# Low-rank products and the first two feed-forward batches placed among the last two correlation batches

## The chip, the cores and the metric

The kernel runs on one core of a Trainium2 chip. The metric is the device time of one execution in microseconds (us), the median of several runs. The engines named below are TensorE (PE in the rows; PEld is its weight load), VectorE (DVE), ScalarE (ACT), GpSimd (POOL) and SyncE (SP, which here only issues DMAs). Each engine works through its own list of instructions in order; semaphores tie the lists together.

## The reference, cut to what matters

The model is a two-layer decoder on x of 8 batches x 128 tokens x 512 features. Layer 0 is a state-space mixer, then an autocorrelation attention against a context, then a quantised linear layer with a low-rank addition; each is followed by a residual sum and a layer norm. Layer 1 (a phasor network, grouped-query attention and a routed low-rank layer) comes after it.

```
x = layernorm(x + mixer(x))                         # stage 0 of the norms
x = layernorm(x + autocorrelation(x, ctx, ctx))     # stage 1
x = layernorm(x + ffn(x))                           # stage 2
# autocorrelation, each batch and feature column:
corr = ifft(fft(q) * conj(fft(k)));  w, idx = top_k(corr, 9);  w = softmax(w)
out[t] = sum_i w_i * v[min(idx_i + t, 127)]
# ffn: w = (qweight - zeros) * scales by groups of 64;  y = x @ (w + lora_B @ lora_A / 16).T + bias
```

The weight of the feed-forward is the same for all 8 batches, and it does not depend on x.

## The kernel before, in words

Everything is written out by hand: each engine has one function with its list of instructions (`@block.tensor`, `@block.scalar`, `@block.gpsimd`, `@block.vector`, `@block.sync`), and the order in that function is the order in the engine's queue. `then_inc(S.name, 1)` raises a semaphore when an instruction ends, `wait_ge(S.name, n)` holds the engine until it has the value n. There is no planner. PSUM has 8 banks of 512 fp32 columns, and each stage says by number which bank it uses.

The correlation stage goes batch by batch (b = 0 to 7). On TensorE a batch is `spectra` (three Fourier products, L627 to L630), `correlate` (eight products in bank 3, L638 and L639), `turn_weights` (four transposes, L655), `weights` (two products of the turned weights, L661 and L662), `values` (L648, L649) and `aggregate` (four products in bank 7, L669). An fp32 product of 512 columns runs as two matmul instructions. Between them VectorE forms the spectrum product (`spectra`, L1741), takes the nine largest of each column and their weights (`topk`, L1749 to L1774; it raises `wn_done`, for which `turn_weights` waits), multiplies weight and value spectra (`products`, L1784 and L1785) and does the two halves of the layer norms: `ln_a` (sum L1573, statistics L1575 to L1577) and `ln_b` (L1581). GpSimd has the power -1/2 between the two halves (`rstd`, L1321), the 7 doubling rounds of a table for the later phasor network (`table_round`, L1434 to L1439) and the bias of the feed-forward (`bias`, L1460). ScalarE evicts PSUM (all its rows have the helper's line, L968).

After the loop, TensorE makes the low-rank products of the feed-forward weight (L709, four products of 16 rows, in the last batch of the loop, ahead of its `aggregate`), VectorE adds them to the dequantised weight (L1837), and then the feed-forward goes batch by batch: `turn` (four transposes of x, L720), ScalarE's eviction (`turned`), four products (L733), `ln_a`, `rstd`, `ln_b`. It uses two banks, 2 and 3 in turn; batch b waits for the sum of batch b - 2. GpSimd adds the bias of batch b to x only after x was transposed, and `ln_a` of stage 2 waits for that bias. The next stage starts with transposes on the same line (L720) and products of 64 columns (L747).

One semaphore value orders the norms of all stages: the list `norms` gives each (stage, batch) its place in the order in which VectorE does them.

SyncE waits for the finished feed-forward weight (`weff_done`) and then loads the weights of the following stages; the first of them, ctxT, dw2, dwin, dwout and dw1, go where nothing of the correlation stage lies, the blocks wk where its scratch tiles lie.

Of the kernel before, what the change touches and what calls it, by code (L numbers as in the profile page):

```python
# [11 lines left out]
ALU = mybir.AluOpType  # L12
# [3 lines left out]
P = 128  # L16
B = 8
L = 128
# [38 lines left out]
KV_EMPTY = tuple(sorted([1 + 1 * KVL + 5, 1 + 2 * KVL + 5] + [1 + l * KVL + 6 for l in range(4)]))  # L57
KV_LAST = 1 + 4 * KVL
OUT_BANK = (2, 6, 5, 4)
NKV, GQ = 8, 4  # L60
TOPK = int(2 * np.log(L))
BIG = 3.0e38
# [70 lines left out]
def decoder_kernel(nc, xT, xtok, ctxT, ctxtok, par, rows, four, win, wx, wdt, wout, qw, sc, ze,  # L133
                   loraA, loraBT, dwin, dw1, dw2, dwout, wq, wk, wv, wo, ra, bwT, out):
    scratch = nc.dram_tensor("bc_scratch", [2, NS, HT], F32, kind="Internal").ap()
    with ExitStack() as ctx:
# [42 lines left out]
        def rw(name):  # L179
# [150 lines left out]


        norms = [(0, 0), (0, 1), (0, 2), (0, 3), (0, 4), (0, 5), (1, 0), (1, 1), (0, 6), (1, 2), (1, 3), (0, 7),
                 (1, 4), (1, 5), (1, 6), (1, 7)]

        def lnc(stage, b):

            if stage < 2:
# [61 lines left out]
        def _(sp):  # L399
# [58 lines left out]
            load(dwout_sb, dwout, S.dwt_in)  # L458
            load(dw1_sb, dw1, S.dwt_in)

            for i in range(NKV):
                if i == 2:
                    sp.wait_ge(S.h0_done, 2)
                    load(wv_sb, wv, S.wv_in)
                if i >= 2:
                    sp.wait_ge(S.kv_ps, 2 * (i - 1))
                load(wk_sb[:, i % 2, :], wk[i], (S.wk_in0, S.wk_in1)[i % 2])
# [26 lines left out]
        def _(pe):  # L494
# [169 lines left out]
            def aggregate(b):  # L664
# [4 lines left out]
                    last = mm(bank[7][:, :], fm[k], m4[:, i, :], start=(i == 0), stop=(i == 3))  # L669
                last.then_inc(S.xat_done, 1)  # L670

            spectra(0)
            pe.wait_ge(S.y_done, 2 * MD)
            out_proj(HB, range(4), 4)
# [2 lines left out]
            spectra(1)  # L677
            values(0)
            for b in range(B):
                turn_weights(b)  # L680
                if b == 2:
                    out_proj(6, (4,), 4)
                if b == 4:
                    out_proj(7, (4,), 4)
                weights(b)
                if b + 1 < B:
                    correlate(b + 1)
                if b == 0:
                    pe.wait_ge(S.x_sum, lnc(0, 4))
                    out_proj(5, range(MD), 4)  # L690
                if b == 1:
                    pe.wait_ge(S.x_sum, lnc(0, 5))
                    out_proj(6, range(4), 4)
                if b == 2:
                    out_proj(6, range(5, MD), 4)
                if b == 3:
                    pe.wait_ge(S.x_sum, lnc(0, 6))
                    out_proj(7, range(4), 4)
                if b == 4:
                    out_proj(7, range(5, MD), 4)  # L700
                if b + 1 < B:
                    values(b + 1)
                else:
                    pe.wait_ge(S.lora_in, 32)
                    pe.wait_ge(S.m12_done, B)
                    pe.wait_ge(S.ee_done, B)
                    pe.wait_ge(S.wT_sb, B)
                    for k in range(KD):
                        mm(bank[1 + k][:, :], lora[:, 0, k * P:(k + 1) * P], lora[:, 1, :],  # L709
                           start=True, stop=True).then_inc(S.lora_done, 1)  # L710
                aggregate(b)
                if b + 2 < B:
                    spectra(b + 2)

            def turn(stage, b, n, bk):
                pe.wait_ge(S.x_done, lnc(stage, b))
                if n >= 2:
                    pe.wait_ge(S.xT_sb, n - 1)
                for k in range(KD):
                    last = nc.tensor.transpose(bank[bk][:, k * P:(k + 1) * P], x_tok[:, b, k * P:(k + 1) * P], ident)  # L720
                last.then_inc(S.xTt, 1)


            turn(1, 0, 0, 0)
            pe.wait_ge(S.weff_done, KD)
            for b in range(B):
                if b + 1 < B:
                    turn(1, b + 1, b + 1, (b + 1) % 2)
                pe.wait_ge(S.xT_sb, b + 1)
                if b >= 2:  # L730
                    pe.wait_ge(S.x_sum, lnc(2, b - 2))
                for k in range(KD):
                    last = mm(bank[2 + b % 2][:, :], x2T[:, k, b * L:(b + 1) * L], weff[:, k, :],  # L733
                              start=(k == 0), stop=(k == KD - 1))
                last.then_inc(S.ffn_done, 1)


            turn(2, 0, B, 0)
# [227 lines left out]
        def _(act):  # L966
# [196 lines left out]
            exponents(0)  # L1163
            spectra(1)
            values(0)
            for b in range(B):
                turned_weights(b)
                if b + 1 < B:
                    exponents(b + 1)
                    values(b + 1)  # L1170
                if b + 2 < B:
                    spectra(b + 2)
                if b == 0:
                    act.wait_ge(S.tab_a, 1)
                    av(tsm[:, 8, :], tsm[:, 7, :], ACT.Tanh).then_inc(S.tab_b, 1)

            def turned(b, n, bk):
                act.wait_ge(S.xTt, n + 1)
                av(x2T[:, :, b * L:(b + 1) * L], bank[bk][:, :].rearrange("p (k t) -> p k t", k=KD),
                   ACT.Identity).then_inc(S.xT_sb, 1)  # L1180

            for b in range(B):
                turned(b, b, b % 2)
            for b in range(B):
                turned(b, B + b, b % 2)
# [138 lines left out]
        def _(pool):  # L1324
# [116 lines left out]
            def table_end():  # L1441
# [2 lines left out]
                gp.tensor_tensor(dsc, rw("scl").rearrange("p (l o) -> p l o", l=DEPTH),  # L1444
                                 pc("twoI").unsqueeze(1).to_broadcast([P, DEPTH, DIM]), ALU.mult).then_inc(S.tab_done, 1)

            rstd(pool, 0, B - 1)
# [9 lines left out]
            def bias(b, n, name):  # L1457

                pool.wait_ge(S.xTt, n + 1)
                gp.tensor_tensor(x_tok[:, b, :], x_tok[:, b, :], rw(name), ALU.add).then_inc(S.xbias, 1)  # L1460
# [48 lines left out]
        def _(dve):  # L1509
# [281 lines left out]
            def x_ln(b):  # L1791
                ln_a(1, b, bank[7][:, :], S.xat_done, b + 1)

            spectra(0)
            topk(0)
            out_ln(HB)
            tables(0)
            for b in range(B):
                if b + 1 < B:
                    spectra(b + 1)  # L1800
                if b == 0:
                    tables(1)
                if b == 1:
                    ln_b(0, 4)
                    out_ln(5)
                    x_ln(0)
                if b == 2:
                    ln_b(0, 5)
                    ln_b(1, 0)
                    x_ln(1)  # L1810
                    plc = tables(2)
                if b == 3:
                    ln_b(1, 1)
                    out_ln(6)
                    x_ln(2)
                if b == 4:
                    ln_b(0, 6)
                    ln_b(1, 2)
# [12 lines left out]
                if b == 4:  # L1831
                    out_ln(7)

            for k in range(KD):
                dve.wait_ge(S.lora_done, k + 1)
                dve.wait_ge(S.deq_done, k + 1)
                v.scalar_tensor_tensor(out=weff[:, k, :], in0=bank[1 + k][:, :], scalar=1.0 / 16, in1=weff[:, k, :],  # L1837
                                       op0=ALU.mult, op1=ALU.add).then_inc(S.weff_done, 1)
            ln_b(1, B - 2)
            x_ln(B - 1)  # L1840
            ln_b(1, B - 1)
            for b in range(B):
# [233 lines left out]
```

## Time and profile before

| | |
|---|---|
| median of 3 runs | 1381.24 us (1378.61 to 1382.99) |
| the profiled execution | 1377.97 us |
| its span, first to last instruction | 1376.2 us |
| mean granted TensorE clock | 0.984 |
| busy share of the span: PE, DVE, ACT, POOL | 93%, 67%, 53%, 47% |
| the stretch of the change, 609.83 to 662.42 us | 52.59 us, of which PE busy 48.39 us |

How it is read: times in rows are us from the start of the span, of one profiled execution. A row of the timeline gives start, duration, engine, line, operation, tiles, count, and in brackets how long the engine had been idle before it and who ended that. Matmuls are pipelined, so the duration in a row goes a little past the start of the next one; steps are best taken from start to start. The clock is given as a share of full speed: 1.00 is 2.4 GHz and 0.50 is 1.2 GHz.

### The profile page before, as it was taken

How to read it: one execution, taken by the hardware profiler on the slowest of the kernel's cores; microseconds unless marked ns; L12 is line 12 of the kernel's file. 1: busy time of each engine (PE TensorE's matmuls, PEld its weight loads, DVE VectorE, ACT ScalarE, POOL GpSimd, SP SyncE). 2: the span in 40 equal slices, each digit the busy share in tenths (PEclk: the TensorE clock that was granted, in tenths of full speed). 3: DMA queues.
4: the chain of work that ended last, by engine and by line, in shares of the span. 5: the costliest groups of instructions: out<-in, count | busy, mean ns of one | idle time of the engine just before them, and what ended most of it. 6: DMA issues, size and time to landing. Idle time of an engine off the chain costs nothing.

```text
span 1376.2 us, 18312 instructions
## 1 busy us (share of the span) xinstructions
PE 1273.4 (93%) x6432; PEld 925.0 (67%) x6432; DVE 920.4 (67%) x1690; ACT 730.7 (53%) x1407; POOL 645.8 (47%) x471
## 2 busy tenths in 40 slices
PE   6996888888899989989999999999998999999996
PEld 5874766667667754444655556778787787888774
DVE  4775999999899877895545444554544465555566
ACT  5489999999988821221222233544443435444441
POOL 4128999999988702216511122633232533333221
PEclk9998999999999999999999999999999999999998
DMA  5002200040000050003100011322221122221110
GB/s 179 9 25 92 93 1 1 32 153 1 1 1 0 26 162 16 8 0 100 70 24 16 0 38 61 97 67 71 68 70 53 63 77 76 69 69 63 39 54 31
DMA packets 29641, 71.45 MB, mean 52 GB/s; under 512 B 3408, under 2 KB 3664, under 8 KB 27632
## 3 DMA queue, kind: packets, MB, share of 16 engines
q1 hardware_dynamic: 29552, 70.30, 15.7%
q8 instruction: 52, 0.85, 0.3%
q14 instruction: 37, 0.30, 0.1%
HBM read 68.12 MB, written 2.16 MB: 51 GB/s over the span
## 4 chain that ended last, share of the span: by engine, by line
PE 68%; DVE 11%; POOL 9%; issue 6%; ACT 4%; DMA 1%; SPq 1%; DVEq 0%; POOLq 0%; ACTq 0%
PE psum L499 9%; PE psum L501 9%; PE psum L500 9%; POOL arena L1401 7%; PE psum L916 4%; PE psum L776 4%; PE psum L943 4%; DVE arena L1671 3%; PE psum L599 3%; PE psum L770 3%; PE psum L574 3%; ACT arena L968 3%; PE psum L588 3%; PE psum L935 2%; PE psum L669 2%
## 5 line engine op out<-in xcount | busy, mean ns | idle before, releaser
L1337 POOL TENSOR_TENSOR w_split<-arena,w_split 128x512 fp32r<-128x512 f32 x128 | 168.0, 1330 | 315.3 <-ACT w_split L968 315.2
L1401 POOL TENSOR_TENSOR arena<-arena 128x1024 f32<-128x1024 f32 x128 | 300.2, 2370 | 29.7 <-DVE arena L1671 29.5
L1671 DVE TENSOR_TENSOR_SCAN arena<-psum,arena 128x512 f32<-128x512 f32 x256 | 290.6, 1202 | 15.7 <-ACT psum L968 15.5
L574 PE MATMUL psum<-prm,arena 128*128 128x128 f32 x1024 | 159.7, 285 | 58.7 <-DVE arena L1671 31.4
L574 PEld LDWEIGHTS psum<-prm,arena 128*128 128x128 f32 x1024 | 115.2, 144 | 120.2 <-issue 53.4
L968 ACT ACTIVATE arena<-psum,ssmC 128x256 f32<-128x256 f32 x448 | 179.5, 497 | 18.0 <-PE psum L574 18.0
L968 ACT ACTIVATE arena<-arena 128x512 f32<-128x512 f32 (+2 forms) x86 | 64.1, 749 | 225.1 <-DVE arena L1946 224.2
L968 ACT ACTIVATE arena<-psum 128x512 f32<-128x512 f32 (+2 forms) x164 | 92.3, 575 | 161.9 <-PE psum L776 48.0
L968 ACT ACTIVATE psum<-arena,amat 128x508 f32<-128x508 f32 x256 | 172.3, 727 | 10.0 <-DVE arena L1671 9.9
L968 ACT ACTIVATE arena<-psum,prm 128x512 f32<-128x512 f32 (+1 forms) x130 | 90.4, 707 | 133.3 <-PE psum L501 70.4
L588 PE MATMUL psum<-prm,arena 128*128 128x128 f32 x1024 | 136.3, 276 | 0.1
L499 PE MATMUL psum<-w_split,o_split 128*128 128x512 f32 x256 | 125.2, 489 | 0.0
L588 PEld LDWEIGHTS psum<-prm,arena 128*128 128x128 f32 x1024 | 119.0, 142 | 0.4 <-ACT arena L968 0.3
L499 PE MATMUL psum<-x_split,w_split 128*128 128x512 f32 x256 | 107.2, 419 | 1.4 <-DVE x_split L1932 1.4
L1963 DVE SCALAR_TENSOR_TENSOR o_split<-psum,prm,o_split 128x512 fp32r<-128x512 f32 x64 | 48.0, 751 | 86.5 <-ACT o_split L968 86.5
L1321 POOL TENSOR_TENSOR lnrs<-lnve,halfneg 128x1 f32<-128x1 f32 x48 | 28.5, 594 | 163.9 <-DVE lnve L1577 163.9
L501 PE MATMUL psum<-x_split,w_split 128*128 128x512 f32 x256 | 100.7, 393 | 0.0
L500 PE MATMUL psum<-x_split,w_split 128*128 128x512 f32 x256 | 100.5, 393 | 0.0
L501 PE MATMUL psum<-w_split,o_split 128*128 128x512 f32 x256 | 100.1, 391 | 0.0
L500 PE MATMUL psum<-w_split,o_split 128*128 128x512 f32 x256 | 99.8, 390 | 0.0
L1943 DVE TENSOR_REDUCE amax<-psum 128x4 f32<-128x512 f32 x64 | 44.1, 689 | 59.3 <-PE psum L916 59.1
L968 ACT ACTIVATE w_split<-arena 128x512 fp32r<-128x512 f32 (+1 forms) x129 | 74.6, 624 | 0.0
(225 smaller groups left out, 2350.7 us busy)
## 6 DMA issues: line engine op xcount, KB each, us to landing
arena<-wq SPq DMA_DIRECT2D x64, 256.0 KB, 2.5
arena<-wo SPq DMA_DIRECT2D x64, 256.0 KB, 2.9
arena<-bc_scratch SPq DMA_DIRECT2D x8, 1024.0 KB, 4.7
arena<-win SPq DMA_DIRECT2D x16, 256.0 KB, 4.1
arena<-xT SPq DMA_DIRECT2D x8, 256.0 KB, 6.0
x_tok<-xtok SPq DMA_DIRECT2D x1, 2048.0 KB, 10.7
arena<-wout SPq DMA_DIRECT2D x8, 256.0 KB, 5.9
arena<-ctxtok SPq DMA_DIRECT2D x1, 2048.0 KB, 7.9
```

The lines of the kernel that those rows point to most:

```text
L499: mm(o, l[0], r[0], start=start, stop=False)
L500: mm(o, l[0], r[1], start=False, stop=False)
L501: return mm(o, l[1], r[0], start=False, stop=stop)
L574: last = nc.tensor.transpose(hT[:, c, b % 2, e, :], hst[:, (2 * k + e) % 4, b * L:(b + 1) * L], ident)
L588: last = mm(bank[6 + e][:, b * L:(b + 1) * L], hTs[:, k % 2, b, e, :], ident, start=(n == 0 and b == 0), stop=(n == NS - 1 and b == HB - 1 ...
L776: last = mm(o, ctxT_sb[:, b // HB, k, (b % HB) * L:(b % HB + 1) * L], wv_sb[:, k, c * 512:(c + 1) * 512], start=(k == 0), stop=(k == KD - 1))
L916: last = mm(bank[1][:, j * P:(j + 1) * P], qT[:, v % 2, j, b * L:(b + 1) * L], KT[:, v % NKV, gb * L:(gb + 1) * L], start=True, stop=True)
L943: mm(bank[3][:, :], V[:, (rv // NKV) * HB + rb, (rv % NKV) * P:(rv % NKV + 1) * P], pT[:, r % 2, :], start=True, stop=True).then_inc(S.av_ ...
L968: return nc.scalar.activation(o, i, f, **k)
L1337: gp.tensor_tensor(out_, whole, hi.bitcast(F32), ALU.subtract).then_inc(done, 1)
L1401: gp.tensor_tensor(bu[:, i % 4, :, :], dtu[:, (2 * j + e) % 4, :].unsqueeze(1).to_broadcast([P, NG, HT]), Brep[:, q * NG:(q + 1) * NG, :], ...
L1671: v.tensor_tensor_scan(hst[:, i % 4, :], bank[decay_slot(i)][:, :], bu[:, (k // NG * 2 + e) % 4, k % NG, :], 0.0, ALU.mult, ALU.add).then_ ...
```

## The change

Three pieces of work are placed earlier in the queues, and the number of compute instructions stays the same. TensorE makes the low-rank products in batch 6, behind `correlate(7)` and ahead of `values(7)`, in banks 0, 1, 2 and 4; VectorE adds them to the weight (`effective`) behind `products(6)` and ahead of `topk(7)`. Of the feed-forward, the transposes of batches 0 and 1 and the products of batch 0 go ahead of `turn_weights(7)`, the transposes of batch 2 behind it, and the products of batch 1 with the transposes of batch 3 ahead of `aggregate(7)`. The products use three banks (2, 4, 3) instead of two, so batch b waits for the sum of batch b - 3. VectorE and GpSimd have the norms of stage 2, batches 0 and 1, in a new place: on VectorE the two `ln_a` go ahead of the last `x_ln`; on GpSimd two biases and two powers go ahead of the power of (1, 7). SyncE waits for the last `topk` ahead of the wk loads, since `weff_done` no longer says that the correlation's scratch is free.

```
+LORA_BANK = (0, 1, 2, 4)
+FFN_BANK = (2, 4, 3)
-                 (1, 4), (1, 5), (1, 6), (1, 7)]
+                 (1, 4), (1, 5), (1, 6), (2, 0), (2, 1), (1, 7), (2, 2), (2, 3), (2, 4), (2, 5), (2, 6), (2, 7)]
 # SyncE, ahead of the wk loads
+            sp.wait_ge(S.wn_done, B)
 # TensorE
+            def ffn(b):
+                pe.wait_ge(S.xT_sb, b + 1)
+                if b >= 3:
+                    pe.wait_ge(S.x_sum, lnc(2, b - 3))
+                for k in range(KD):
+                    last = mm(bank[FFN_BANK[b % 3]][:, :], x2T[:, k, b * L:(b + 1) * L], weff[:, k, :],
+                              start=(k == 0), stop=(k == KD - 1))
+                last.then_inc(S.ffn_done, 1)
+            def lora_update():
+                pe.wait_ge(S.lora_in, 32)
+                pe.wait_ge(S.qf_sb, B)
+                pe.wait_ge(S.x_sum, lnc(0, 7))
+                for k in range(KD):
+                    mm(bank[LORA_BANK[k]][:, :], lora[:, 0, k * P:(k + 1) * P], lora[:, 1, :],
+                       start=True, stop=True).then_inc(S.lora_done, 1)
             for b in range(B):
+                if b == B - 1:
+                    pe.wait_ge(S.weff_done, KD)
+                    turn(1, 0, 0, 0)
+                    turn(1, 1, 1, 1)
+                    ffn(0)
                 turn_weights(b)
+                if b == B - 1:
+                    turn(1, 2, 2, 0)
...
+                if b + 2 == B:
+                    lora_update()
                 if b + 1 < B:
                     values(b + 1)
                 else:
-                    pe.wait_ge(S.lora_in, 32)
-                    pe.wait_ge(S.m12_done, B)
-                    pe.wait_ge(S.ee_done, B)
-                    pe.wait_ge(S.wT_sb, B)
-                    for k in range(KD):
-                        mm(bank[1 + k][:, :], lora[:, 0, k * P:(k + 1) * P], lora[:, 1, :],
-                           start=True, stop=True).then_inc(S.lora_done, 1)
+                    ffn(1)
+                    turn(1, 3, 3, 1)
                 aggregate(b)
...
-            turn(1, 0, 0, 0)
-            pe.wait_ge(S.weff_done, KD)
-            for b in range(B):
-                if b + 1 < B:
-                    turn(1, b + 1, b + 1, (b + 1) % 2)
...
+            for b in range(2, B):
+                if b + 2 < B:
+                    turn(1, b + 2, b + 2, b % 2)
+                ffn(b)
 # ScalarE
             for b in range(B):
+                if b == B - 1:
+                    turned(0, 0, 0)
+                    turned(1, 1, 1)
                 turned_weights(b)
 # GpSimd
             for b in range(KD, B):
+                if b == B - 1:
+                    pool.wait_ge(S.row_in, 16)
+                    for i in range(2):
+                        bias(i, i, "fbias")
+                    for i in range(2):
+                        rstd(pool, 2, i)
                 rstd(pool, 1, b)
                 for k in rounds[2 * (b - KD):2 * (b - KD) + 2]:
                     table_round(k)
             link(gp.tensor_copy(ctab[DIM:P, :, :], stab[DIM:P, :, :]))
-            pool.wait_ge(S.row_in, 16)
-            bias(0, 0, "fbias")
+            bias(2, 2, "fbias")
             for b in range(B):
-                if b + 1 < B:
+                if 2 <= b < B - 1:
                     bias(b + 1, b + 1, "fbias")
-                rstd(pool, 2, b)
+                if b >= 2:
+                    rstd(pool, 2, b)
 # VectorE
+            def effective():
+                for k in range(KD):
+                    dve.wait_ge(S.lora_done, k + 1)
+                    dve.wait_ge(S.deq_done, k + 1)
+                    v.scalar_tensor_tensor(out=weff[:, k, :], in0=bank[LORA_BANK[k]][:, :], scalar=1.0 / 16,
+                                           in1=weff[:, k, :], op0=ALU.mult, op1=ALU.add).then_inc(S.weff_done, 1)
                 products(b)
+                if b == 6:
+                    effective()
                 if b + 1 < B:
                     topk(b + 1)
...
             ln_b(1, B - 2)
+            for b in range(2):
+                ln_a(2, b, bank[FFN_BANK[b]][:, :], S.ffn_done, b + 1)
             x_ln(B - 1)
+            ln_b(2, 0)
+            ln_b(2, 1)
             ln_b(1, B - 1)
-            for b in range(B):
-                ln_a(2, b, bank[2 + b % 2][:, :], S.ffn_done, b + 1)
-                if b >= 1:
+            for b in range(2, B):
+                ln_a(2, b, bank[FFN_BANK[b % 3]][:, :], S.ffn_done, b + 1)
+                if b > 2:
                     ln_b(2, b - 1)
```

## Rows read from the trace of the kernel before

**Rows 1.** The page: busy time of each engine, and the last chain by engine.

```profile
PE 1273.4 (93%) x6432; PEld 925.0 (67%) x6432; DVE 920.4 (67%) x1690; ACT 730.7 (53%) x1407; POOL 645.8 (47%) x471
PE 68%; DVE 11%; POOL 9%; issue 6%; ACT 4%; DMA 1%; SPq 1%; DVEq 0%; POOLq 0%; ACTq 0%
```

**Rows 2.** The chain of waits, 604 to 664 us: start, duration, what.

```profile
617.47 0.70 DVE arena L1774
...
637.79 1.27 POOL x_tok L1460
...
651.41 0.44 PE psum L720 x4
651.84 3.44 PE psum L733 x8
```

**Rows 3.** TensorE's timeline, 608.8 to 664 us.

```profile
609.61 0.39 PE L639 MATMUL psum<-arena 128*128 128x128 f32 x2
611.42 1.13 PE L648 MATMUL psum<-arena 128*128 128x512 f32 x2 [1.43 <-DVE arena L1785]
...
613.24 3.60 PE L669 MATMUL psum<-arena 128*128 128x512 f32 x8
618.31 0.63 PE L655 MATMUL psum<-prm,arena 128*128 128x128 f32 x4 [1.47 <-DVE arena L1774]
619.72 1.10 PE L661 MATMUL psum<-arena 128*128 128x512 f32 x2 [0.78 <-ACT arena L968]
...
621.60 3.96 PE L709 MATMUL psum<-arena 16*128 16x512 f32 x8
625.49 5.09 PE L669 MATMUL psum<-arena 128*128 128x512 f32 x8
630.42 1.04 PE L720 MATMUL psum<-prm,x_tok 128*128 128x128 f32 x8
631.70 3.70 PE L733 MATMUL psum<-arena 128*128 128x512 f32 x8 [0.25 <-ACT arena L968]
635.24 0.60 PE L720 MATMUL psum<-prm,x_tok 128*128 128x128 f32 x4
...
639.99 3.67 PE L733 MATMUL psum<-arena 128*128 128x512 f32 x8 [0.27 <-DVE x_tok L1573]
...
662.42 1.04 PE L720 MATMUL psum<-prm,x_tok 128*128 128x128 f32 x8
```

**Rows 4.** Windows: length, each engine's busy time, then granted clock, DMA share, GB/s.

```profile
223.00:226.00 3.00, 1.57 (x9) 1.13 (x10) 3.00 (x4) 2.04 (x5) 2.34 (x2) 0.93 0.00 0
226.00:228.00 2.00, 2.00 (x11) 2.00 (x10) 2.00 (x3) 2.00 (x6) 1.66 (x1) 0.50 0.03 8
609.83:662.42 52.59, 48.39 (x134) 22.22 (x133) 33.51 (x83) 7.38 (x15) 29.82 (x54) 0.97 0.22 66
616.67:619.72 3.05, 0.80 (x6) 0.45 (x5) 2.95 (x6) 0.60 (x1) 0.00 (x0) 1.00 0.00 0
624.75:628.50 3.75, 3.75 (x6) 1.43 (x5) 2.16 (x4) 0.00 (x0) 0.45 (x2) 0.54 0.38 70
```

**Rows 5.** VectorE's timeline, 611 to 640 us.

```profile
611.28 0.89 DVE L1749 MAX8 arena<-psum 128x8 f32<-128x128 f32 x4
...
620.20 0.15 DVE L1577 TENSOR_SCALAR lnve<-lnmv 128x1 f32<-128x1 f32 x1
...
623.98 2.48 DVE L1837 SCALAR_TENSOR_TENSOR arena<-psum,arena 128x512 f32<-128x512 f32 x4
...
639.15 0.69 DVE L1573 TENSOR_TENSOR x_tok<-x_tok,psum 128x512 f32<-128x512 f32 x1 [5.15 <-POOL x_tok L1460]
```

**Rows 6.** ScalarE's timeline, the exponents of batch 7.

```profile
613.53 1.14 ACT L968 ACTIVATE arena<-psum,arena 128x128 f32<-128x128 f32 x4 [7.42 <-DVE arena L1756]
```

**Rows 7.** GpSimd's timeline: the last operation of the rounds of 620 to 625 us.

```profile
624.77 0.43 POOL L1439 TENSOR_TENSOR arena<-arena 128x128 f32<-128x128 f32 x1
```

**Rows 8.** Line L1581 on VectorE, 605 to 668 us: ns least/median/most, first and last start.

```profile
L1581 DVE TENSOR_SCALAR x_tok<-x_tok,lnmv,lnrs x12: 537/540/1487, 606.8 to 665.3; 128x512 f32<-128x512 f32 x12
```

More of the change, by code:

```diff
@@ L332, in decoder_kernel @@
         norms = [(0, 0), (0, 1), (0, 2), (0, 3), (0, 4), (0, 5), (1, 0), (1, 1), (0, 6), (1, 2), (1, 3), (0, 7),
-                 (1, 4), (1, 5), (1, 6), (1, 7)]
+                 (1, 4), (1, 5), (1, 6), (2, 0), (2, 1), (1, 7), (2, 2), (2, 3), (2, 4), (2, 5), (2, 6), (2, 7)]
         def lnc(stage, b):
-            if stage < 2:
+            if stage < 3:
                 return norms.index((stage, b)) + 1
@@ L670, in aggregate, with turn @@
                 last.then_inc(S.xat_done, 1)
+            def turn(stage, b, n, bk):
+                pe.wait_ge(S.x_done, lnc(stage, b))
+                if n >= 2:
+                    pe.wait_ge(S.xT_sb, n - 1)
+                for k in range(KD):
+                    last = nc.tensor.transpose(bank[bk][:, k * P:(k + 1) * P], x_tok[:, b, k * P:(k + 1) * P], ident)
+                last.then_inc(S.xTt, 1)
+            def ffn(b):
[13 more added lines that the diff above has]
+                       start=True, stop=True).then_inc(S.lora_done, 1)
             spectra(0)
@@ L713, in _ @@
                     spectra(b + 2)
[L715 to L721, printed above, removed]
-            turn(1, 0, 0, 0)
-            pe.wait_ge(S.weff_done, KD)
-            for b in range(B):
-                if b + 1 < B:
-                    turn(1, b + 1, b + 1, (b + 1) % 2)
[L729 to L735, printed above, removed]
+            for b in range(2, B):
+                if b + 2 < B:
+                    turn(1, b + 2, b + 2, b % 2)
+                ffn(b)
             turn(2, 0, B, 0)
@@ L1165, in _, with turned @@
             values(0)
+            def turned(b, n, bk):
+                act.wait_ge(S.xTt, n + 1)
+                av(x2T[:, :, b * L:(b + 1) * L], bank[bk][:, :].rearrange("p (k t) -> p k t", k=KD),
+                   ACT.Identity).then_inc(S.xT_sb, 1)
             for b in range(B):
+                if b == B - 1:
+                    turned(0, 0, 0)
+                    turned(1, 1, 1)
                 turned_weights(b)
@@ L1175, in _ @@
                     av(tsm[:, 8, :], tsm[:, 7, :], ACT.Tanh).then_inc(S.tab_b, 1)
[L1177 to L1180, printed above, removed]
-            for b in range(B):
+            for b in range(2, B):
                 turned(b, b, b % 2)
@@ L1445, in table_end, with bias @@
                                  pc("twoI").unsqueeze(1).to_broadcast([P, DEPTH, DIM]), ALU.mult).then_inc(S.tab_done, 1)
+            def bias(b, n, name):
+                pool.wait_ge(S.xTt, n + 1)
+                gp.tensor_tensor(x_tok[:, b, :], x_tok[:, b, :], rw(name), ALU.add).then_inc(S.xbias, 1)
             rstd(pool, 0, B - 1)
@@ L1455, in _ @@
             link(gp.tensor_copy(ctab[DIM:P, :, :], stab[DIM:P, :, :]))
-            def bias(b, n, name):
-                pool.wait_ge(S.xTt, n + 1)
-                gp.tensor_tensor(x_tok[:, b, :], x_tok[:, b, :], rw(name), ALU.add).then_inc(S.xbias, 1)
-            pool.wait_ge(S.row_in, 16)
-            bias(0, 0, "fbias")
+            bias(2, 2, "fbias")
             for b in range(B):
-                if b + 1 < B:
+                if 2 <= b < B - 1:
                     bias(b + 1, b + 1, "fbias")
-                rstd(pool, 2, b)
+                if b >= 2:
+                    rstd(pool, 2, b)
                 if b < DEPTH:
@@ L1792, in x_ln @@
                 ln_a(1, b, bank[7][:, :], S.xat_done, b + 1)
+            def effective():
+                for k in range(KD):
+                    dve.wait_ge(S.lora_done, k + 1)
+                    dve.wait_ge(S.deq_done, k + 1)
+                    v.scalar_tensor_tensor(out=weff[:, k, :], in0=bank[LORA_BANK[k]][:, :], scalar=1.0 / 16,
+                                           in1=weff[:, k, :], op0=ALU.mult, op1=ALU.add).then_inc(S.weff_done, 1)
             spectra(0)
@@ L1832, in _ @@
                     out_ln(7)
[L1834 to L1838, printed above, removed]
             ln_b(1, B - 2)
+            for b in range(2):
+                ln_a(2, b, bank[FFN_BANK[b]][:, :], S.ffn_done, b + 1)
             x_ln(B - 1)
+            ln_b(2, 0)
+            ln_b(2, 1)
             ln_b(1, B - 1)
-            for b in range(B):
-                ln_a(2, b, bank[2 + b % 2][:, :], S.ffn_done, b + 1)
-                if b >= 1:
+            for b in range(2, B):
+                ln_a(2, b, bank[FFN_BANK[b % 3]][:, :], S.ffn_done, b + 1)
+                if b > 2:
                     ln_b(2, b - 1)
```

## The prediction, written before the change was timed

> **What bounds the kernel now.** I read the page first. TensorE is busy 93% of the span and holds 68% of the chain that ended last [rows 1], so the question is where TensorE stands still and whether the change fills that. The window table shows the stretch that the change touches: of 52.59 us TensorE is busy 48.39, at a mean clock of 0.97 [rows 4]. So 4.2 us are idle, and some more is lost to the clock.
>
> TensorE's timeline says where. After `correlate(7)` (last row at 609.61, so the next could go at 609.83) it waits until 611.42 for VectorE's `products(6)`: 1.59 us. After `aggregate(6)`, whose eight instructions of 0.43 end at 616.67, it waits until 618.31 for `topk(7)`: 1.64 us. Between `turn_weights(7)` at 618.31 and `weights(7)` at 619.72 lie 1.41 us, of which 0.78 are a wait for ScalarE's eviction [rows 3]. The chain of waits agrees: there VectorE's L1774 at 617.47 leads into TensorE, and later GpSimd's bias (L1460 at 637.79) leads by VectorE's sum into `ffn(2)` [rows 2].
>
> The clock is the other loss. In the window from 624.75 to 628.50, where TensorE is busy throughout, the granted clock is 0.54, and so most of it is at the lower level of 1.2 GHz; the quiet stretch ahead of it, 616.67 to 619.72, has 0.80 us busy of 3.05 [rows 4]. The prices show in TensorE's rows: the low-rank products take 3.89 (621.60 to 625.49) and `aggregate(7)` 4.93 (625.49 to 630.42), where eight such instructions take 3.44 elsewhere [rows 2, 3]. That is 0.45 + 1.49 = 1.94 us.
>
> **The change part by part.** No compute instruction is added or removed; 3 pieces move into the gaps. I walk TensorE's queue anew from 609.83, with each step taken from start to start.
>
> Low-rank products: 8 instructions, 3.44 (as L733 at 651.84 [rows 2]; the same 512 columns), to 613.27. Their inputs were there before. `values(7)` may then start at once, since `products(6)` ends at 611.4; 1.82 (611.42 to 613.24) to 615.09. `aggregate(6)` 3.43, to 618.52. Two `turn` and the wait for their eviction 1.28 (630.42 to 631.70), to 619.80. `ffn(0)` 3.54 (631.70 to 635.24), to 623.34. `turn_weights(7)` until `weights(7)` 1.41, to 624.75; the `turn` of batch 2 (0.44) lies in the wait for ScalarE. `weights(7)` 1.88 (619.72 to 621.60), to 626.63. `ffn(1)` 3.44 and a `turn` 0.44, to 630.51. `aggregate(7)` 3.44, to 633.95. Four pairs of `turn` and `ffn` at 3.88, and two `ffn` alone at 3.44, to 656.35. Before, the transposes of the next stage followed at 662.42 [rows 3], so TensorE is there 6.1 us earlier. Where it comes from: 1.59 + 1.64 of waits filled, 1.94 of clock, 0.44 of a hidden `turn`, and 0.43 at `ffn(2)`, which comes at 639.99 in place of 639.12 + 0.44 (the third bank takes away its wait of 0.27 [rows 3]); together 6.04, the rest is rounding.
>
> This holds if nothing else is late. Four places could be.
>
> VectorE: the four additions (2.48 us [rows 5]) move from behind `products(7)`, where TensorE's `aggregate(7)` hid them, to ahead of `topk(7)`, which decides when `turn_weights(7)` may start. The last addition needs the last low-rank product (613.27 and some 0.2), so `topk(7)` starts at about 614.1 rather than 611.28 [rows 5] and ends 2.9 later, at 618.16 + 2.9 = 621.1 [rows 2]. In front of that TensorE now has work until 623.34: a margin of 2.2 us. Without that cover they would cost 2.9. If instead all four additions waited for the whole of the low-rank products, (613.5 + 2.48 + 6.9) `topk(7)` would end at 622.9, still in time; so both ends are 0, and I take 0.
>
> ScalarE: the eviction of batch 0 stands behind the exponents of batch 7 (613.53, 1.14 long [rows 6], now about 2.9 later, 616.4 to 617.6) and two evictions of `values(7)` (0.60 each, as the one in the window from 616.67 [rows 4]), so it is free at 618.8, about when the first `turn` ends (619.0). Margin 0.2; each us of delay would cost one, at most the 1.4 until `topk(7)`'s end, and I take 0.
>
> GpSimd: rstd of (1, 6) and two rounds ran from VectorE's 620.20 + 0.15 to 624.77 + 0.43 = 625.2 [rows 5, 7]; 2.9 later that is 628.1. The two biases behind them (1.27 each [rows 2]) end at 629.4 and 630.6, so VectorE does its two `ln_a` of stage 2 by about 633, and is free when `aggregate(7)` ends at 633.95. From the end of `aggregate(7)` over `x_ln(7)`, the power, the last round, the copy and the bias to the end of VectorE's next sum it took from 630.42 to 639.15 + 0.69 = 639.84, 9.4 us [rows 3, 5]. The same chain now ends at 643.4 with the sum of batch 2. With three banks only `ffn(5)` needs that, at 633.95 + 3 x 3.88 + 0.44 = 646.0: margin 2.6. Before, `ffn(2)` already stood on it.
>
> SyncE: its loads start when the additions end, at 614 in place of 623.98 + 2.48 = 626.5 [rows 5], and the wk loads wait for `topk(7)` at 621. Those are issued earlier than before as well, and TensorE needs them only in the stage behind 673 us. I take 0. The transfers themselves lie in the stretch already (DMA share 0.22 [rows 4]) and come some 12 us sooner; no row prices a transfer beside these products, so I bound it by some tenths on either side and take 0.
>
> The Trainium skill, SBUF — State Buffer, section "SBUF: two separate sides", says that VectorE and GpSimd arbitrate for one port pair that the first holds for its whole instruction while the other stands still. The trace has L1581 at 0.540 in the middle and 1.487 at most [rows 8], which fits, though the row doesn't name the cause. Three `ln_b` now lie beside the last table round; by that rule, as an estimate, GpSimd is 3 x 0.54 = 1.6 later and the margin of 2.6 shrinks to 1.0. The sum stays as it is; it speaks for the third rival.
>
> So the span of the profiled execution, 1376.2, would be 1370.1, and its own time of 1377.97 would be 1371.9. Behind 662.42 everything hangs on this chain (h0 from TensorE, then the phasor network), so I see nothing that gives the 6.1 back. The median of the runs shown, 1381.24, is 3.3 above the profiled execution; from it I forecast 1381.24 - 6.1 = 1375.1, rounded to 1375.
>
> **The rivals.**
>
> First, the lower clock comes all the same, at another place. For it: the clock falls in other quiet stretches too, as behind 223 to 226 us (1.57 us busy of 3.00) [rows 4], and around `turn_weights(7)` and the two first `turn` under 1 us of idle time and 1.8 us of transposes (4 times 0.44) remain. Against it: the two long waits are gone. Price: 3.75 us at 0.54 lose 1.7 against full clock; gain 4.4, 1376.8.
>
> Second, VectorE becomes the bound and the change only swaps who waits. If the work ahead of `turn_weights(7)` didn't count, the end would be bounded by `topk(7)` at 621.1, 2.2 earlier than TensorE's own walk; so `topk(7)` would have to be 2.2 later before it costs anything and 8.3 later before the gain is gone. The additions at twice their 2.48 would not do. The filled gaps could also come back in part, as new waits of 0.3 to 1 at each of the seven new seams. Time 1377.5 to 1381.2; I call it 1380.
>
> Third, slower: GpSimd's queue. VectorE stands at `ln_a(2, 0)` until GpSimd has added the first bias, behind rounds that start only after `topk(7)`; `x_ln(7)` and the power of (1, 7) stand behind that. Up to about 2.6 us of delay it costs nothing, from there one us for each, with 8.7 late the gain is gone, and from 12.8 the kernel is slower by over 0.3%: 1386. Against it: the whole chain is 9.4 us long and would have to more than double.
>
> **How the numbers follow.** The forecast of 1375 has 0.64, the first rival 0.16, the second 0.13, the third and whatever else makes it slower 0.07. From no change a measurement of this kernel can tell about 0.3%, 4.1 us. Of the forecast's cases nearly all (0.62) lie beyond that, of the first rival's 0.10, none of the second's: faster 0.72, same 0.21, slower 0.07. The three runs before lie 4.4 us apart, so a median can be 2 off. The range goes from 1371 (all of the 6.1 and 4 below from the spread of runs, as the fastest run lies 2.6 below the median) to 1380.5, which takes in the first rival and most of the second.
>
> **What would show it.** In the changed kernel's timeline the low-rank products stand at about 609.8 with no idle time ahead of `values(7)`; L655 of batch 7 stands at about 623.3, 5 us later than before, with VectorE's L1774 done some 2 us earlier; the window 624 to 629 has a clock of 1.00; the transposes of the next stage begin near 656.3; and `ffn(5)` has no wait for VectorE. It is wrong if TensorE waits for L1774 in batch 7, if L733 waits for a sum that waits for L1460, if the clock is 0.5 in a stretch of 3 us between 615 and 660, or if what is gained at 656 is missing at the end of the span.

## The result and the profile after

The changed kernel took 1373.17 us (median of 8 runs, 1371.88 to 1376.54), the kernel before 1381.38 in the same series (8 runs, 1378.61 to 1383.32). The ratio is 0.9956 with a 95% interval of 0.9944 to 0.9967, a gain of 6.1 us; the two medians alone lie 8.2 us apart, a ratio of 0.9941. In the second series the ratio was 0.9948 (0.9933 to 0.9962). The forecast was 1375 with a range of 1371 to 1380.5.

The page of the profiled execution (1372.74 us, span 1371.0) shows busy time of each engine and the last chain by engine, as [rows 1] do of before. TensorE's work is the same, and its share of the chain is 69%.

```profile
PE 1271.2 (93%) x6432; PEld 923.8 (67%) x6432; DVE 920.7 (67%) x1690; ACT 731.0 (53%) x1407; POOL 646.6 (47%) x471
PE 69%; DVE 10%; POOL 9%; issue 6%; ACT 4%; DMA 1%; DVEq 0%; SPq 0%; POOLq 0%; ACTq 0%
```

TensorE's timeline answers to [rows 3]. The low-rank products are L697 now, the transposes L680, the feed-forward L688, `aggregate` L672.

```profile
610.47 0.39 PE L642 MATMUL psum<-arena 128*128 128x128 f32 x2
610.79 3.70 PE L697 MATMUL psum<-arena 16*128 16x512 f32 x8
614.41 1.12 PE L651 MATMUL psum<-arena 128*128 128x512 f32 x2
...
616.23 3.60 PE L672 MATMUL psum<-arena 128*128 128x512 f32 x8
619.67 1.04 PE L680 MATMUL psum<-prm,x_tok 128*128 128x128 f32 x8
620.95 3.70 PE L688 MATMUL psum<-arena 128*128 128x512 f32 x8 [0.25 <-ACT arena L983]
624.49 0.60 PE L658 MATMUL psum<-prm,arena 128*128 128x128 f32 x4
624.93 0.60 PE L680 MATMUL psum<-prm,x_tok 128*128 128x128 f32 x4
625.87 1.10 PE L664 MATMUL psum<-arena 128*128 128x512 f32 x2 [0.34 <-ACT arena L983]
...
647.02 10.47 PE L688 MATMUL psum<-arena 128*128 128x512 f32 x24
657.33 1.04 PE L680 MATMUL psum<-prm,x_tok 128*128 128x128 f32 x8
```

Both long waits are gone: nothing stands ahead of L697 and of `values(7)` (L651), and in front of `turn_weights(7)` (L658) no wait for VectorE is left. What remains are 0.25 and 0.34 us for ScalarE's evictions. From the end of `correlate(7)` (610.47 + 0.22) to the transposes of the next stage at 657.33 it is 46.64 us; before it was 52.59. The window of that stretch, columns as in [rows 4], has TensorE busy for all but 0.59 us, at full clock:

```profile
610.69:657.33 46.64, 46.05 (x135) 21.84 (x134) 33.57 (x83) 7.27 (x15) 29.80 (x54) 1.00 0.24 74
```

Two pieces of its chain of waits (start, duration, what) show what took the place of VectorE's and GpSimd's in [rows 2]: the chain goes through `aggregate(7)` and the whole feed-forward on TensorE alone.

```profile
631.70 3.44 PE psum L672 x8
635.13 0.44 PE psum L680 x4
635.57 3.44 PE psum L688 x8
...
647.19 10.30 PE psum L688 x24
```

VectorE's timeline gives the end of `topk(7)` (L1799) and the sum that waits for GpSimd's bias, which answers to the last of [rows 5]; ScalarE's gives the evictions of blocks 0 and 1.

```profile
621.25 0.69 DVE L1799 TENSOR_TENSOR arena<-arena 128x512 f32<-128x512 f32 x1
...
643.89 0.69 DVE L1598 TENSOR_TENSOR x_tok<-x_tok,psum 128x512 f32<-128x512 f32 x1 [5.17 <-POOL x_tok L1469]
```

```profile
620.30 1.08 ACT L983 ACTIVATE arena<-psum 128x512 f32<-128x512 f32 x2 [0.88 <-PE psum L680]
```

`topk(7)` is done at 621.94, 2.55 before TensorE asks for it. VectorE still waits 5.17 for GpSimd, as before (5.15), but the sum is done at 644.58 and `ffn(5)` needs it at 647.02.

The span is shorter by 5.2 us only, though the stretch gained 5.95. In this execution `correlate(7)` ended 0.86 later than in the profiled one of before, ahead of anything that was changed. The clock has a part in that: a stretch of 3.4 us at 1.2 GHz stands near 77 us here and near 226 us there. Several of the experiments are about it.

### The profile page after: what moved, and what is told of

Its sections match the earlier page's. It is cut to its first block, busy times and chain, and to the rows that moved or that the text cites. A ratio compares the mean times of both kernels' runs of the same rounds, so it can differ in the third digit from the quotient of the medians.

```text
span 1371.0 us, 18309 instructions
## 1 busy us (share of the span) xinstructions
PE 1271.2 (93%) x6432; PEld 923.8 (67%) x6432; DVE 920.7 (67%) x1690; ACT 731.0 (53%) x1407; POOL 646.6 (47%) x471
## 4 chain that ended last, share of the span: by engine, by line
PE 69%; DVE 10%; POOL 9%; issue 6%; ACT 4%; DMA 1%; DVEq 0%; SPq 0%; POOLq 0%; ACTq 0%
PE psum L502 10%; PE psum L504 9%; PE psum L503 9%; POOL arena L1420 8%; PE psum L931 4%; PE psum L791 4%; PE psum L958 4%; DVE arena L1696 4%; PE psum L785 3%; PE psum L602 3%; PE psum L577 3%; ACT arena L983 3%; PE psum L591 2%; PE psum L688 2%; PE psum L672 2%
```

## The experiments

Eleven runs followed. Each execution lists its mean granted clock, so I also give a number that takes the clock out: time x clock, averaged over the timed runs. It is what the run would have taken at 2.4 GHz if all of it followed TensorE. That isn't quite so (some 17 us at 1.2 GHz around 126 us have TensorE mostly idle, in all kernels alike), so only differences between kernels are read from it. It does not take the clock out where TensorE waits for another engine, as in the last two rows. The last column is time minus that product.

| kernel | timed runs | mean us | mean clock | time x clock | difference |
|---|---|---|---|---|---|
| before (second to fourth series) | 75 | 1379.73 | 0.98287 | 1356.09 | 23.64 |
| changed (two series) | 14 | 1373.71 | 0.98421 | 1352.03 | 21.69 |
| one batch further ahead (two series) | 11 | 1370.71 | 0.98464 | 1349.65 | 21.06 |
| low-rank part alone | 11 | 1381.05 | 0.98209 | 1356.32 | 24.73 |
| third bank alone | 10 | 1379.79 | 0.98290 | 1356.19 | 23.60 |
| fillers in two waits | 12 | 1379.02 | 0.98342 | 1356.15 | 22.87 |
| fillers in all waits | 12 | 1383.20 | 0.98417 | 1361.30 | 21.90 |
| changed, VectorE 1.4 later | 10 | 1374.07 | 0.98360 | 1351.53 | 22.54 |
| changed, VectorE 4.3 later | 10 | 1376.59 | 0.98310 | 1353.32 | 23.27 |
| changed, GpSimd 5.3 later | 10 | 1377.70 | 0.98390 | 1355.52 | 22.18 |

The standard error of the product is 0.08 us for before, 0.2 for the changed kernel, and 0.15 to 0.5 for the others.

**The yardstick.**

> The changed kernel once more, as the yardstick of this series. If its gain is what the walk through TensorE's queue says (5.95 us between the end of correlate(7) and the transposes of the next stage, in its profile), the ratio to the kernel before is 0.9957 +- 0.001. Rival: the medians of the first series (8.2 us apart) are nearer to the truth, because the changed kernel also has fewer stretches at the lower clock elsewhere; then 0.994.

Measured: 1374.3 us, ratio 0.9948 (0.9933 to 0.9962), between the two. Its profile does not look like the first one: the lower clock is there, at another place.

```profile
611.50 3.69 PE L697 MATMUL psum<-arena 16*128 16x512 f32 x8
615.12 1.34 PE L651 MATMUL psum<-arena 128*128 128x512 f32 x2
616.25 1.91 PE L652 MATMUL psum<-arena 128*128 128x512 f32 x2
617.96 4.28 PE L672 MATMUL psum<-arena 128*128 128x512 f32 x8
```

L652, of which the counterpart in the profile of before (L649) is 1.02 us long, takes 1.91 here. TensorE was busy throughout from 607.83 until the clock fell at 615.91. The stretch takes 48.34 us, and 1.71 less (the half of 3.4 us at 1.2 GHz) is 46.63, the first profile's 46.64. So the order of the queue is worth the same in both, and the clock comes on top.

**The low-rank part alone**: the cover of VectorE's additions is taken away.

```
+                if b + 2 == B:
+                    lora_update()
                 if b + 1 < B:
                     values(b + 1)
-                else:
-                    ...
                 aggregate(b)
 # VectorE
+                if b == 6:
+                    effective()
```

> The kernel before with the low-rank products in batch 6 and the additions ahead of topk(7), as in the change, but with the whole feed-forward behind the loop and on two banks, as before. It takes the cover away from the additions. Theory 1 (the additions are free only because ffn(0) and the transposes stand in front of turn_weights(7)): TensorE waits 2.5 to 3 us for topk(7), weights(7) comes 2.9 later than before, and since the low-rank products no longer cover products(7), TensorE waits another 2.4 there; aggregate(7) ends where it did, within 1.5 us, and the ratio is 0.999 to 1.000. Theory 2 (filling the wait of 1.59 ahead of values(7) with the low-rank products is by itself worth its 3.4 us): 3 us faster, ratio 0.9978.

Measured: ratio 1.0006 (0.9997 to 1.0015). TensorE's timeline has both waits of theory 1, the first one short because the lower clock (614 to 617) had made TensorE itself 1.7 late:

```profile
620.88 0.63 PE L657 MATMUL psum<-prm,arena 128*128 128x128 f32 x4 [0.56 <-DVE arena L1778]
...
626.68 5.40 PE L671 MATMUL psum<-arena 128*128 128x512 f32 x8 [2.44 <-DVE arena L1789]
```

Theory 1 stands. Filling the wait ahead of `values(7)` gains nothing as long as the additions that follow from it stand on the path to `turn_weights(7)`, and as long as the products' old place was a cover itself. The gain needs the feed-forward in front of `turn_weights(7)` and of `aggregate(7)`; no run parts these two places.

**The third bank alone.**

```
-                if b >= 2:
-                    pe.wait_ge(S.x_sum, lnc(2, b - 2))
+                if b >= 3:
+                    pe.wait_ge(S.x_sum, lnc(2, b - 3))
...
-                    last = mm(bank[2 + b % 2][:, :], x2T[:, k, b * L:(b + 1) * L], weff[:, k, :],
+                    last = mm(bank[FFN_BANK[b % 3]][:, :], x2T[:, k, b * L:(b + 1) * L], weff[:, k, :],
```

> The kernel before with three feed-forward banks (2, 4, 3) in place of two, and the wait for the sum of batch b - 3; nothing is moved. By the walk the third bank takes away the wait of 0.27 us ahead of ffn(2) and lets it start at 639.6; the next stage comes 0.4 us earlier, ratio 0.9997, which no timing here can tell from 1. Rival: the wait goes to ffn(3), as the sum that it then needs comes from the same GpSimd chain; then nothing is gained.

Measured: ratio 1.0004 (0.9995 to 1.0013). In the profile `ffn(2)` has no wait, and the stretch takes 53.79 us, 50.38 without 6.8 us at 1.2 GHz; the two profiles of before give 50.88 and 50.89. So the profile shows the 0.4 us that the walk gave, as 0.5, and the timing can't see them.

**The clock, first try**: idle products in two waits of the kernel before.

```
+            def fill(bk):
+                mm(bank[bk][:, :], fm["q"], ctx_sb[:, 0, :], start=True, stop=True)
+                mm(bank[bk][:, 0:256], fm["q"], ctx_sb[:, 0, 0:256], start=True, stop=True)
...
+                if b == B - 1:
+                    fill(2)
                 turn_weights(b)
...
+                if b + 2 == B:
+                    fill(1)
```

> The kernel before with two idle products (512 and 256 columns, 1.29 us, into a free bank, never read) in each of the two waits, ahead of values(7) and ahead of turn_weights(7); nothing else is moved. It asks for the clock's part alone. Theory 1 (the quiet stretch at 616.7 to 619.7 is what the lower clock behind 624 us follows): the clock is 1.00 from 610 to 660, the low-rank products and aggregate(7) take 3.44 each, and what hangs on them comes 1.5 to 1.9 us earlier; ratio 0.9988. Theory 2 (the lower clock comes whatever TensorE does there, or at another place): a stretch of some 3.5 us at 0.50 stays, and the ratio is 1.000.

Measured: ratio 0.9994 (0.9983 to 1.0005). The windows of its trace around `topk(7)` and behind (columns as in [rows 4]) show the quiet stretch filled, 2.08 us busy in place of 0.80, and the lower clock all the same:

```profile
615.78:618.82 3.04, 2.08 (x10) 1.02 (x8) 2.94 (x6) 0.60 (x1) 0.00 (x0) 1.00 0.00 0
...
624.00:627.50 3.50, 3.50 (x5) 1.37 (x5) 2.01 (x4) 0.00 (x0) 0.31 (x1) 0.51 0.39 75
```

The ratio alone would allow either theory. By the profile, theory 1 falls as I had put it: the stretch at 1.2 GHz near 624 us does not hang on the quiet time at 616.7 to 619.7. The mean clock of the runs rose a little, 0.98287 to 0.98342, which is hardly clear of their spread, so I filled more.

**The clock, second try**: idle products ahead of `values(1)` to `values(7)` and in the other waits of the last batches.

```
+                if b == B - 1:
+                    fill(2)
                 turn_weights(b)
+                if b >= 5:
+                    pe.wait_ge(S.x_sum, lnc(0, 7))
+                    fill(4, 0)
...
                 if b + 1 < B:
+                    fill(1)
+                if b + 1 < B:
                     values(b + 1)
```

> The kernel before with idle products (into a free bank, never read) in every wait of TensorE ahead of values(1) to values(7) (1.29 us each), ahead of turn_weights(7) (1.29), and in the eviction waits behind turn_weights(5) to (7) (0.43 each); no work is moved. It asks whether idle time in the correlation stage is what the lower clock of 3.41 us near 624 follows, as fillers in the last two waits alone left it there. Theory 1 (it is, but through waits further ahead): no stretch below full clock between 500 and 660 us in the profile, mean clock of the runs up from 0.983 to about 0.984, one stretch of 3.41 us fewer, which gives back up to 1.7 us where TensorE sets the pace: ratio 0.9985 to 0.9995. Theory 2 (idle time there has no part in it): the stretch is still there, ratio 1.000, the mean clock as before.

Measured: ratio 1.0024 (1.0012 to 1.0036), slower, because in batches 0 to 4 `values` mostly had no wait to fill (time x clock is 5.2 above before). The two halves of theory 1 part here. Its profile has the lower clock again, right behind 15.2 us in which TensorE was idle for 0.65:

```profile
614.30:629.50 15.20, 14.55 (x40) 6.33 (x38) 13.47 (x41) 2.71 (x7) 6.64 (x25) 1.00 0.00 1
629.75:633.25 3.50, 3.50 (x6) 1.47 (x6) 1.65 (x3) 0.00 (x0) 0.00 (x0) 0.51 0.41 84
```

But the mean clock of its 12 runs is 0.98417, close to that of the changed kernel, and the difference column 21.90 against 23.64. So over many runs this denser stage keeps a higher clock, though not in each. Which idle time counts, and whether idle time alone does it, remains open.

**A second profile of before.**

> The kernel before once more, for a second profile. The first one had a clock of 0.984, the mean of its 35 timed runs is 0.9826, so a usual run has about one stretch of 3.41 us at 1.2 GHz more than the profiled one. Theory 1 (a stretch near 624 us belongs to this kernel): it is there again, and from the end of correlate(7) to the transposes of the next stage it takes 52.6 us, 50.9 without what the clock costs. Theory 2 (where such a stretch falls is chance): the part from correlate(7) on is at full clock and takes 50.9, and other stretches stand elsewhere.

Measured: 1378.16 us in one run. The lower clock stands behind 622 us again, for twice as long (6.8 us), and the stretch takes 54.30 us; `aggregate(7)` took 6.38 from start to the next start (623.80 to 630.18), where in the first profile it was 4.93. Theory 1 holds as to the place, and with 50.89 without what the clock costs; the length was twice what it said. Put together, the profiles with the order of before have 3.4, 6.8 and (third bank) 6.8 us at 1.2 GHz in this stretch. Those of the changed order have 0 and 3.4, with VectorE 1.4 later 3.4, and with VectorE 4.3 later or GpSimd 5.3 later 6.8 each. So the profiles by themselves do not part the two orders; the mean clocks of the table do.

**VectorE later**, by two and by six additions behind the four, ahead of `topk(7)`.

```
                 if b == 6:
                     effective()
+                    for _ in range(2):                      # 6
+                        link(v.tensor_tensor(spare[:, :], ctx_sb[:, 0, :], ctx_sb[:, 1, :], ALU.add))
```

> The changed kernel with two more additions of 512 columns (0.72 us each, into a tile never read) on VectorE behind the four of the feed-forward, ahead of topk(7): VectorE 1.45 later. Theory 1 (the nearest margin is that of turn_weights(7), 2.6 us in the changed kernel's trace): no wait for VectorE, the time is the changed kernel's, ratio 0.995 +- 0.0015. Theory 2 (ScalarE's queue is nearer: the eviction of block 0 stands behind the exponents and had 0.88 us of idle time ahead): the eviction comes 0.55 later, ffn(0) with it, and with it everything up to the next stage, 0.55 us.

Measured: ratio 0.9954 (0.9938 to 0.9969), no cost. In its profile ScalarE was idle for 1.12 ahead of the eviction, because the lower clock had made TensorE 1.7 late; so the profile can't tell the two theories apart, and the mean (time x clock 1351.53 against 1352.03) shows no 0.55, though series of one kernel differ by up to 0.4 in that product.

> The same with six more additions, 4.3 us. Theory 1 (margin 2.6 at turn_weights(7) decides): ffn(0) starts where it did, TensorE waits 1.7 for topk(7), and the next stage comes 1.7 later; ratio to the kernel before 0.996 to 0.997. Theory 2 (ScalarE's queue decides): ffn(0) starts 4.3 - 0.9 = 3.4 later, turn_weights(7) behind it finds topk(7) done, and the next stage comes 3.4 later; ratio 0.997 to 0.998.

Measured: ratio 0.9973 (0.9961 to 0.9986). TensorE's timeline names the engine:

```profile
624.53 5.40 PE L689 MATMUL psum<-arena 128*128 128x512 f32 x8 [1.92 <-ACT arena L984]
629.77 0.60 PE L659 MATMUL psum<-prm,arena 128*128 128x128 f32 x4
```

`ffn(0)` waits 1.92 for ScalarE's eviction, where it was 0.25, and `turn_weights(7)` behind it has no wait for VectorE at all, though `topk(7)` ended some 4.5 us later than in the changed kernel. Theory 2's engine is the right one. Its size of 3.4 can't be read from this profile: ahead of the wait the lower clock had made TensorE 1.7 late, which covers that much of ScalarE's delay, and 1.92 - 0.25 = 1.67 is what is left. The two add up to 3.4, and the means lie 2.9 us apart (1376.59 against 1373.71).

**GpSimd later.**

```
             link(gp.tensor_copy(ctab[DIM:P, :, :], stab[DIM:P, :, :]))
+            for _ in range(4):
+                link(gp.tensor_tensor(spare[:, :], rw("fbias"), rw("bout"), ALU.add))
```

> The changed kernel with four more additions of 512 columns (1.27 us each and a little between, 5.4 in all, into a tile never read) on GpSimd behind the last table round, ahead of the bias of batch 2. It measures the third rival's margin: the sum of batch 2 ended at 644.6 in the changed kernel's trace and ffn(5), the first to need it, began at 647.0. Theory 1 (margin 2.5, as the walk says): ffn(5) waits 2.9, the next stage comes 2.9 later, ratio to the kernel before 0.997. Theory 2 (GpSimd's chain was hidden further, as its later biases catch up): no wait, ratio 0.995. Theory 3 (no margin): 5.4 later, ratio 0.999.

Measured: ratio 0.9978 (0.9966 to 0.999), time x clock 3.5 above the changed kernel. The wait is where theory 1 has it, and as long:

```profile
651.25 12.23 PE L689 MATMUL psum<-arena 128*128 128x512 f32 x24 [2.88 <-DVE x_tok L1601]
```

**A version that goes one batch further.** The low-rank products and additions go into batch 5, the first two transposes and `ffn(0)` into batch 6.

```
+                if b == B - 2:
+                    turn(1, 0, 0, 4)
...
-                if b + 2 == B:
+                if b + 3 == B:
                     lora_update()
+                if b + 2 == B:
+                    turn(1, 1, 1, 1)
+                    ffn(0)
 # VectorE
-                if b == 6:
+                if b == 5:
                     effective()
```

> The same change one batch further ahead: the low-rank products and the additions in batch 5, the first two transposes and ffn(0) in batch 6, so that VectorE's additions stand ahead of topk(6) and no longer ahead of topk(7). Theory 1 (TensorE's idle time is what counts, VectorE's additions cost nothing as long as TensorE has work in front of turn_weights): TensorE fills the wait of 1.43 us ahead of values(6) and half of one eviction wait as well, and the transposes of the next stage come 1.5 to 2 us earlier than in the changed kernel; ratio to the kernel before about 0.9943. Theory 2 (the additions delay topk(6), and batch 6 as a whole comes 2.9 later on VectorE, which then is the bound): TensorE waits for L1774's counterpart in batch 6, and the ratio is no better than the changed kernel's, 0.9957 to 0.998.

Measured: 1370.26 us, ratio 0.9925 (0.9912 to 0.9938). Theory 1: TensorE's timeline has no wait for VectorE from 594 us to the end of the correlation stage, and the low-rank products stand where 1.43 us had been idle.

```profile
596.23 3.69 PE L699 MATMUL psum<-arena 16*128 16x512 f32 x8
599.85 1.13 PE L653 MATMUL psum<-arena 128*128 128x512 f32 x2
...
608.12 0.60 PE L682 MATMUL psum<-prm,x_tok 128*128 128x128 f32 x4
609.11 1.10 PE L666 MATMUL psum<-arena 128*128 128x512 f32 x2 [0.39 <-ACT arena L985]
...
621.71 0.60 PE L660 MATMUL psum<-prm,arena 128*128 128x128 f32 x4
```

> The version one batch further ahead once more, for a narrower interval. If it saves what its timeline says (6.1 us at full clock against the kernel before, 2.0 more than the change), and the clock gives 2 to 3 us more as in its first five runs, the ratio is 0.9925 to 0.994. Rival: its first runs were lucky in the clock, and only the 6.1 us remain: 0.9956.

Measured: 1370.46 us, ratio 0.9945 (0.9931 to 0.996) against a faster set of before (1378.81). That is just outside the range that I gave, and the interval takes in both it and the rival's 0.9956. Over both series the mean is 3.0 us below the changed kernel's and time x clock 2.4 below. In the first profiles of both, at full clock, the part from the end of `correlate(6)` to the transposes of the next stage takes 58.42 here and 61.07 in the changed kernel, 2.65 less (expected 1.5 to 2). It beats both kernels.

## Why the prediction was right, and which of its steps was not

**The walk through TensorE's queue** gave 46.52 us for the stretch; it took 46.64 in the first profile and 46.63 in the second without the clock's part. Each start in the walk is within 0.3 us of the row, if both are counted from the end of `correlate(7)`. The largest miss is its first term: the low-rank products take 3.62 at full clock (610.79 to 614.41), not the 3.44 of the 128-row products that I put in for them.

**What the walk compared it with** is where it was weak. Of the 6.1 us I gave 1.94 to the clock, laid those to the quiet stretch ahead of `topk(7)` and expected a clock of 1.00 behind it. As the low-rank products take 3.62 in any case, 0.18 of the 1.94 was no loss by the clock; 3.4 us at 1.2 GHz cost 1.7. At equal clock the change is worth 50.88 - 46.64 = 4.24 us in the stretch and 4.06 in time x clock. The other 1.95 us of the gain in the means (1379.73 to 1373.71) are in the difference column, 23.64 to 21.69, with a standard error of 0.5. So the size of the term agrees on the average, but as far as the runs show that is luck, for the cause that I gave failed its test: fillers in just those waits left the lower clock in place. In the changed kernel's second profile the clock is 0.50 for 3.4 us from 615.91, which I had named as a sign of being wrong. That is the first rival, at its price (48.34 - 46.64 = 1.70 us); but I gave it 0.16 as an event for itself, and it happens in many executions of either kernel. The changed kernel has less of it on the average.

**The four margins.** VectorE's, 2.2 predicted, was 2.55, and its 2.9 us of delay were hidden; without the feed-forward as a cover no gain is left (ratio 1.0006). ScalarE's, 0.2 predicted, was 0.88, and it is the nearest one for a delay of VectorE, ahead of VectorE's own: the six additions showed it. GpSimd's, 2.6 predicted, was 2.4 (644.58 to 647.02), and the 5.3 us of added work cost 2.88. SyncE's loads came some 12 us earlier and met TensorE at full clock in the first profile; no cost is seen (`aggregate(6)` took its 3.44 beside them).

**The rule of the port pair** (the Trainium skill, SBUF — State Buffer, section "SBUF: two separate sides") made GpSimd 1.6 us later by an estimate. The section says it of a VectorE instruction in a two-port mode or with two SBUF inputs; no row names the mode of `ln_b`. The three `ln_b` did lie next to GpSimd's work (from 636.91 on), but one of them, that of (1, 7), had lain there before too (633.17), so the estimate counted one too many. GpSimd's power of (1, 7) took 0.87 beside them in place of 0.55, and the chain from the end of `aggregate(7)` to the end of the sum took 634.97 to 644.58, 9.6 us against 9.4 before. So the measurement bears out 0.2 of the 1.6.

**The third bank** I priced at 0.43; alone it gave 0.5 in the stretch and nothing that the timing can tell.

**The second and third rival** did not occur. For the third, the GpSimd experiment shows the price as put, one us for each beyond the margin.

**The median** of 1375 missed by 1.8 us. It was reckoned as 6.1 below 1381.24, and the median of before in the same series was 1381.38, so the miss lies not there but in the 8.2 us between the medians. Against the 75 later runs of before the means are 6.0 apart (1379.73 to 1373.71), and single runs of one kernel spread by more than 1.8, so the miss points to no term of the walk.

## What to carry to other kernels

Work moved into an engine's idle time is worth that idle time only if what hangs on it stays covered at its new place: here the whole change gave 4.2 us at equal clock, and the same products in the same gap without the feed-forward behind them gave nothing. When times lie within a few us of each other, compare time x granted clock over many runs before reading a profile pair; two profiles alone would have told a wrong story on the clock. A queue walk from start to start, with every margin written down, also says where the next gap can be filled: the version one batch further ahead came out of it.

## What the runs showed of the hardware that I had not expected

The granted clock fell to 1.2 GHz for about 3.4 or 6.8 us at a time, apart from the 17 us near 126, and in this stage it did so behind stretches with hardly any idle time (0.65 us idle in 15.2 with idle products in the waits, none in the 8.08 ahead of the fall in the changed kernel's second profile). Such a stretch cost TensorE's fp32 products half its length, 1.70 us for 3.4. In all thirteen profiles one stands near 310 us; near 620 us one stands in ten of them, all but those of the first changed run and of the two runs of the further version. The spread of a kernel's runs, some 3 to 8 us, is in good part the clock: over the 75 runs of before the standard deviation is 1.68 us in time and 0.73 in time x clock.

What sets the stretches off is not settled. A denser stage had a higher mean clock over many runs (the changed kernel, the further version, fillers in all waits), though not in each. The traces also show a rival that no run tests: the low-rank products, the only ones of the kernel with 16 rows in place of 128. In all ten profiles the stretch near 620 us begins 3.1 to 4.7 us behind their start, near 625 us with the products in their old place and near 615 us in the new one; with idle products in all waits it begins at 629.77, behind this row:

```profile
626.09 3.70 PE L721 MATMUL psum<-arena 16*128 16x512 f32 x8
```

Three profiles have a second stretch, at 627.83 (low-rank part alone), 625.68 (VectorE 4.3 later) and 652.55 (GpSimd 5.3 later), each 1.1 to 1.3 us behind the end of a wait of 1.9 to 2.9 us. That the low-rank products or those waits cause the fall is not shown: the three profiles without the stretch have the products too, and no run leaves them out.
